# Bias rows in the second slot, half-width tiles in the first chunk, and run-wise evictions with eight output banks in the last stage

## The chip, the cores and the metric

One Trainium2 chip, one of its cores. The metric is device microseconds of one execution, the median of the runs shown. The granted TensorE clock has two levels, written as 1.00 (2.4 GHz) and 0.50 (1.2 GHz) in the profile.

## The reference, cut to what matters

The program chains four residual layers on x (64 sequences, 64 positions, 256 features) and a condition vector per sequence, all in float32:

```
x = x + layer0(x, cond)     # self attention and cross attention to 4 condition tokens, gate, LN, FFN, LN
x = x + rnn(x, cond)        # h = tanh(h @ Wh + x_t @ Wx + b), 64 steps
x = x + lstm(x, cond)       # 64 steps
x = x + layer3(x, cond[:, None, :])
```

In layer 0, with g the condition:

```
g_tokens = (g @ Wg + bg).reshape(B, 4, D)                 # keys and values of the cross attention
gate  = sigmoid(concat(is_ctx, cs_ctx) @ Wgate + bgate)   # is_ctx, cs_ctx after Wo and bo
fused = gate * cs_ctx + (1 - gate) * is_ctx
x = ln(x + fused); x = ln(x + gelu(x @ W1 + b1) @ W2 + b2); return x @ Wout + bout
```

In layer 3 (the kernel's last stage) the taps of the convolution are the condition itself, 64 positions times 64 sequences:

```
conv = conv_b + sum(x_pad[:, k:k + L, :] * conv_w[k, 0] for k in range(K))
proj = conv @ Wp + bp; B_t = softplus(proj[..., :N]); C_t = tanh(proj[..., N:])
u = x @ Ws + bs
state = decay * state + dt * b_t * u_t; y_t = c_t * state     # a scan over the positions
return y @ Wo + bo
```

## The kernel before, in words

The five engines run hand-written queues that meet at semaphores; an instruction waits only where the code says `wait_ge`. Three stages follow each other.

**Layer 0** works in 8 chunks of 8 sequences; a chunk has 4 slots of two sequences (128 rows). Each engine has a function `slot(c, p)` that lists its part of slot p of chunk c. The pair of a slot goes down a pipeline over the later slots: its attention products are projected one slot later (`project`, L1263 to L1267 on TensorE, biased by `add_bias`, L1501 on VectorE), turned and sent up the FFN two slots later (`turn_x1`, L1272; `ff_up`, L1302, whose products ScalarE evicts with `gelu`, L1676), sent down the FFN three slots later (`ff_down`, L1311; added up by VectorE's `add_ff`, L1523, which signals `y_done`), and out after four (`out_proj`, L1320). Inside a slot TensorE issues `scores` (L1200 to L1213), then the parts of earlier pairs, then `transposes` (L1221, L1224), which need VectorE's softmax (`maxima` L1465, `shift` L1472, ScalarE's exponential L1620, `sums` L1479 to L1489), then a piece of the next chunk's keys, queries, values or folded products, then `pv` (L1239) and `ff_up`. The next slot's `scores` wait for ScalarE's copy of the `pv` result (`copy_context`, L1640).

Chunk 0 also sets up constants. `condition` (L1088) multiplies the condition by Wg in 16 matmuls of 128 output rows. In slot 0 TensorE runs `gate_constants` (L1119), `fold_values` (L1152), which VectorE (`fold_copy`, L1443) and ScalarE (L1646) copy out, `value_tile` (L1181) and `bias_rows` (L1129 and L1133): the bias of the projection spread over all 128 rows. VectorE's `bias_rows` (L1433 to L1436) evicts these in the same slot. SyncE sends the folded products through DRAM and loads them back (`load_vw`, L1027); `project` waits for these loads.

**The two scans** run 64 steps each, interleaved. Their matmuls are all one helper, `product` (L470), in pieces of 64 output columns.

**The last stage** (from 908 us on) is: the input products' last steps (`input_rows`, L530), evicted by VectorE's `inputs` (L716); the convolution in 8 parts (`convolve`, L545), each in two banks, evicted by VectorE (L723) and ScalarE (L878); 16 groups of four transposes (`turn_conv`, L597), evicted by `copy_conv` (L762 on VectorE, L887 on ScalarE); the projections to the state inputs and gates (`project_conv`, L608); softplus, drive and scan on VectorE (`softplus` L731, `drive` L736, `scan` L743, read-out L749), with the exponentials and logarithms of the softplus on ScalarE (L864 to L870); and the output rows (`out_rows`, L619 and L626), which add x, transposed, to the product of y with Wo in one bank. TensorE writes 16 output tiles of one bank each, in eight calls of two; VectorE (L754) and ScalarE (L901) copy them out, and SyncE stores each (L461). GpSimd adds the output bias into x (L949) meanwhile.

What sets the order on VectorE at the end is a list written out by hand: `inputs` 0 to 2, the eight evictions with `inputs(3)` behind the fourth, `copy_conv`, then `steps_in` 0 and 1, `states(0)`, `steps_in(2)`, `states(1)`, `steps_in(3)`, `out_copy(0)`, `states(2)`, `out_copy(1)`, `states(3)`, `out_copy` 2 and 3, where `states(j)` is softplus, drive, scan and read-out of quarter j.

## Time and profile before

| what | value |
|---|---|
| median of 3 runs | 978.91 us (978.51 to 981.56) |
| the profiled execution's own time | 981.5 us |
| its span, first to last instruction | 979.5 us |
| mean granted TensorE clock | 0.985 |
| TensorE busy | 936.4 us (96%) |
| VectorE, ScalarE, GpSimd busy | 553.5, 493.0, 207.4 us |
| chain that ended last, by engine | PE 82%, DVE 6%, ACT 3%, issue 3% |

In the profile PE is TensorE, DVE VectorE, ACT ScalarE, POOL GpSimd and SPq the queue of SyncE. A float32 matmul shows as two instructions, a transpose as one. The scans end near 908 us, the last stage takes the other 71 us. The time of the table's second line, not the median, belongs to the trace.

### The profile page before, as it was taken

How to read it: one execution, taken by the hardware profiler on the slowest of the kernel's cores; microseconds unless marked ns; L12 is line 12 of the kernel's file. 1: busy time of each engine (PE TensorE's matmuls, PEld its weight loads, DVE VectorE, ACT ScalarE, POOL GpSimd, SP SyncE). 2: the span in 40 equal slices, each digit the busy share in tenths (PEclk: the TensorE clock that was granted, in tenths of full speed). 3: DMA queues.
4: the chain of work that ended last, by engine and by line, in shares of the span. 5: the costliest groups of instructions: out<-in, count | busy, mean ns of one | idle time of the engine just before them, and what ended most of it. 6: DMA issues, size and time to landing. Idle time of an engine off the chain costs nothing.

```text
span 979.5 us, 33969 instructions
## 1 busy us (share of the span) xinstructions
PE 936.4 (96%) x13716; PEld 801.6 (82%) x13716; DVE 553.5 (57%) x1330; ACT 493.0 (50%) x1206; POOL 207.4 (21%) x329
## 2 busy tenths in 40 slices
PE   9779999999999999999999898999999999999797
PEld 6657878878788878778878777999999999999554
DVE  2665766856766766766766743234344343443655
ACT  1235565565655655646556453444444444443563
POOL 2022222221322222232231222111111111111410
PEclk9879999999999999999999999999999999999998
DMA  9621222221321322122221032112221100000005
GB/s 302 178 66 23 66 66 44 74 65 37 103 46 44 86 43 85 44 43 86 51 56 44 1 87 63 30 42 46 47 43 39 38 13 15 15 14 19 9 1 171
DMA packets 73308, 57.36 MB, mean 59 GB/s; under 512 B 42656, under 2 KB 57888, under 8 KB 73248
## 3 DMA queue, kind: packets, MB, share of 16 engines
q1 hardware_dynamic: 73248, 56.52, 22.2%
q8 instruction: 43, 0.70, 0.3%
q14 instruction: 17, 0.14, 0.0%
HBM read 35.39 MB, written 12.71 MB: 49 GB/s over the span
## 4 chain that ended last, share of the span: by engine, by line
PE 82%; DVE 6%; ACT 3%; issue 3%; POOL 0%; ACTq 0%; DVEq 0%; POOLq 0%
PE psum L470 30%; PE psum L1302 12%; PE psum L1311 10%; PE psum L1162 3%; PE psum L1207 3%; PE psum L1169 2%; PE psum L1181 2%; PE psum L1221 2%; PE psum L1320 2%; PE psum L1263 2%; PE psum L1266 2%; PE psum L1239 2%; PE psum L1272 1%; PE psum L1267 1%; PE psum L1264 1%
## 5 line engine op out<-in xcount | busy, mean ns | idle before, releaser
L470 PEld LDWEIGHTS psum<-arena 128*64 128x64 f32 x7744 | 290.6, 137 | 3.4 <-issue 1.9
L470 PE MATMUL psum<-arena 128*64 128x64 f32 (+1 forms) x7744 | 291.6, 238 | 1.7 <-issue 1.6
L1302 PE MATMUL psum<-arena 128*128 128x128 f32 x1024 | 122.5, 278 | 2.4 <-ACT arena L1646 1.8
L1302 PEld LDWEIGHTS psum<-arena 128*128 128x128 f32 x1024 | 116.7, 192 | 5.6 <-issue 3.4
L1311 PE MATMUL psum<-arena 128*128 128x256 f32 x512 | 118.9, 385 | 0.6 <-ACT arena L1676 0.6
L1311 PEld LDWEIGHTS psum<-arena 128*128 128x128 f32 x512 | 94.6, 190 | 13.6 <-ACT arena L1676 0.8
L1465 DVE TENSOR_REDUCE arena<-psum 128x16 f32<-128x1024 f32 x32 | 39.2, 1224 | 116.0 <-PE psum L1213 116.0
L1676 ACT ACTIVATE arena<-psum,arena 128x128 f32<-128x128 f32 x256 | 71.9, 372 | 26.7 <-PE psum L1302 26.6
L1747 POOL TENSOR_TENSOR arena<-arena 128x256 f32<-128x256 f32 x32 | 23.3, 729 | 287.1 <-DVE arena L1501 287.1
L802 ACT ACTIVATE arena<-psum 128x256 f32<-128x256 f32 x64 | 24.6, 385 | 100.4 <-PE psum L470 100.4
L653 DVE TENSOR_TENSOR arena<-arena 128x128 f32<-128x128 f32 x64 | 18.7, 292 | 86.8 <-ACT arena L802 86.8
L1620 ACT ACTIVATE arena<-arena 128x1024 f32<-128x1024 f32 x32 | 33.8, 1057 | 64.5 <-DVE arena L1472 64.5
L1651 ACT ACTIVATE arena<-arena 128x256 f32<-128x256 f32 x32 | 13.4, 417 | 96.7 <-DVE arena L1501 96.7
L1479 DVE TENSOR_REDUCE arena<-arena 128x16 f32<-128x1024 f32 x32 | 39.0, 1219 | 30.8 <-ACT arena L1620 30.8
L1764 POOL TENSOR_TENSOR arena<-arena 128x1 f32<-128x1 f32 x64 | 38.3, 598 | 76.2 <-DVE arena L1534 76.1
L927 POOL COPY arena<-arena 128x128 f32 (+1 forms) x64 | 27.0, 422 | 114.7 <-DVE arena L681 114.7
L921 POOL COPY arena<-arena 128x256 f32 (+1 forms) x32 | 20.3, 636 | 141.2 <-DVE arena L666 136.8
L1676 ACT ACT_TABLE_LOAD x30 | 38.5, 1283 | 16.6 <-PE psum L1302 16.2
L819 ACT ACTIVATE psum<-arena 128x512 f32<-128x512 f32 (+1 forms) x96 | 45.0, 511 | 0.1
L1221 PE MATMUL psum<-arena 128*128 128x128 f32 x256 | 35.1, 283 | 6.9 <-DVE arena L1485 6.9
L1485 DVE TENSOR_TENSOR arena<-arena 128x1024 f32<-128x1024 f32 x32 | 39.2, 1225 | 1.1
L1239 PEld LDWEIGHTS psum<-arena 128*32 128x32 f32 x1024 | 16.3, 110 | 28.7 <-issue 28.7
(158 smaller groups left out, 1575.4 us busy)
## 6 DMA issues: line engine op xcount, KB each, us to landing
arena<-in_xT SPq DMA_DIRECT2D x16, 512.0 KB, 4.4
vw_dram<-arena SPq DMA_DIRECT2D x32, 256.0 KB, 4.0
arena<-vw_dram SPq DMA_DIRECT2D x64, 128.0 KB, 2.7
arena<-arena SPq DMA_DIRECT2D x64, 64.0 KB, 2.4
arena<-in_x_nat SPq DMA_DIRECT2D x8, 512.0 KB, 4.2
arena<-arena SPq DMA_DIRECT2D x128, 32.0 KB, 2.9
arena<-taps_dram SPq DMA_DIRECT2D x16, 256.0 KB, 3.6
out<-arena SPq DMA_DIRECT2D x16, 256.0 KB, 2.2
```

The costliest lines, as they stand in the source:

```text
L470: x = mm(psum[COLS * c:COLS * c + COLS, bank, at:at + n], w[:, COLS * c:COLS * c + COLS], src, start=False, stop=stop, skip_group_check=True)
L819: return ac(psum[:, bank, 0:n * P].rearrange("p (g b) -> p g b", b=P), rows.unsqueeze(2).broadcast_to([P, n, P]), ACT.Copy)
L1221: pe.transpose(pT_ps[:, i, :], e[:, i * P:(i + 1) * P], ident)
L1239: x = mm(ctx_ps[32 * j:32 * j + 32, g, half * 64:half * 64 + 64], v_bd[:, 2 * p + half, 4 * g + j].rearrange("p h e -> p (h e)"), pT[:, 4 ...
L1302: x = mm(psum[:, 6 + half, j * P:(j + 1) * P], w1[:, k, f * P:(f + 1) * P], x1T[:, k, :], start=k == 0, stop=k == 1)
L1311: x = mm(psum[:, 6, 0:D], hT[:, k, :], w2[:, k, :], start=k == 0, stop=k == FT - 1)
L1465: dve.tensor_reduce(nmax, s3, AX.X, ALU.max).then_inc(nmax_done, 1)
L1479: dve.tensor_reduce(rsum, e3, AX.X, ALU.add).then_inc(rsum_done, 1)
L1485: tt(e3, e3, rinv.unsqueeze(2).broadcast_to([P, H, T]), ALU.mult).then_inc(p_done, 1)
L1620: ac(e, e, ACT.Exp, scale=SCALE).then_inc(exp_done, 1)
L1676: ac(hT[:, f, :], psum[:, 6 + f // 4, f % 4 * P:(f % 4 + 1) * P], ACT.Gelu, bias=cols[:, c0:c0 + 1]).then_inc(gelu_done, 1)
L1764: tt(rstd[:, w:w + 1], ve[:, w:w + 1], neg_half, ALU.pow).then_inc(scaled, 1)
```

## The change

In the first chunk:

- `condition` and `gate_constants` write each output tile as two halves of 64 columns in place of one of 128.
- `bias_rows` moves from slot 0 to slot 1, on TensorE behind `project` and in front of `transposes`, on VectorE behind `sums` and in front of `add_bias`, which now also waits for it.
- In chunk 0 alone (slots 2 and 3) `ff_up` stands in front of `transposes`, no longer behind `pv`.

In the last stage:

- The convolution's evictions walk the sequences outside and the 8 taps inside: they write runs of eight and read the bank in steps of 64 elements. Before, they read the bank in order and wrote with a step of 128 elements (512 bytes).
- VectorE's `inputs` stand behind the evictions 1 to 4, no longer all three in front.
- `out_rows` uses banks 2 to 5 for even quarters and 0, 1, 6, 7 for odd ones, so it waits for the copies of two quarters back; the first odd quarter waits until the last projections are evicted from these banks.
- The read-out multiplication goes from VectorE to GpSimd; on VectorE `steps_in(3)` moves ahead of `states(1)`, and `out_copy(0)` behind `states(2)`.

```diff
+        def row_bank(m):
+            return (2, 3, 4, 5, 0, 1, 6, 7)[m % 8]
...
             def out_rows(j, i):
-                banks = 2 + i, 4 + i
-                pe.wait_ge(o_done[i], 2 * j)
+                if j == 1 and i == 0:
+                    pe.wait_ge(b_done, 4)
+                    pe.wait_ge(ct_done, 4)
+                banks = [row_bank(4 * j + 2 * h + i) for h in range(2)]
+                pe.wait_ge(o_done[i], count(2 * (j - 1)))
...
-            for j in range(3):
-                inputs(j)
             for i in range(8):
                 dve.wait_ge(conv_ps, i + 1)
-                dve.tensor_copy(conv[:, :, 8 * i:8 * i + 8].rearrange("p b d -> p d b"),
-                                psum[:, 2 + 2 * (i % 2), :].rearrange("p (d b) -> p d b", b=B)
+                dve.tensor_copy(conv[:, :, 8 * i:8 * i + 8],
+                                psum[:, 2 + 2 * (i % 2), :].rearrange("p (d b) -> p b d", b=B)
                                 ).then_inc(conv_done[0], 1)
-                if i == 3:
-                    inputs(3)
+                if 0 < i < 5:
+                    inputs(i - 1)
...
-            def read_out(j):
-                dve.wait_ge(scan_done, j + 1)
-                dve.wait_ge(ct_done, j + 1)
-                tt(y3[:, j, :], st3[:, j % 2, :], ct[:, j, :], ALU.mult).then_inc(yy_done, 1)
...
             steps_in(1)
             states(0)
             steps_in(2)
+            steps_in(3)
             states(1)
-            steps_in(3)
+            states(2)
             out_copy(0)
-            states(2)
+            states(3)
             out_copy(1)
-            states(3)
             out_copy(2)
...
-                ac(conv[:, :, 64 + 8 * i:64 + 8 * i + 8].rearrange("p b d -> p d b"),
-                   psum[:, 3 + 2 * (i % 2), :].rearrange("p (d b) -> p d b", b=B), ACT.Copy
+                ac(conv[:, :, 64 + 8 * i:64 + 8 * i + 8],
+                   psum[:, 3 + 2 * (i % 2), :].rearrange("p (d b) -> p b d", b=B), ACT.Copy
                    ).then_inc(conv_done[1], 1)
...
+            for j in range(4):
+                pool.wait_ge(scan_done, j + 1)
+                pool.wait_ge(ct_done, j + 1)
+                apart(pool)
+                pool.tensor_tensor(y3[:, j, :], st3[:, j % 2, :], ct[:, j, :], ALU.mult).then_inc(yy_done, 1)
...
-                        x = mm(psum[:, 3, jk * B:(jk + 1) * B], wg[:, k, jk * P:(jk + 1) * P], condT[:, k, :],
-                               start=k == 0, stop=k == 1)
+                        for h in range(2):
+                            x = mm(psum[64 * h:64 * h + 64, 3, jk * B:(jk + 1) * B],
+                                   wg[:, k, jk * P + 64 * h:jk * P + 64 * h + 64], condT[:, k, :],
+                                   start=k == 0, stop=k == 1)
...
                     value_tile(0, 0)
-                    bias_rows()
...
                 if closed:
                     out_proj(*closed)
+                if first_slot(c, p, 1):
+                    bias_rows()
+                filling = isinstance(c, int) and c == 0
+                if filling and fed:
+                    ff_up(*fed)
                 if opens(c):
                     transposes(c, p)
...
                     pv(c, p)
-                if fed:
+                if fed and not filling:
                     ff_up(*fed)
...
                 dve.wait_ge(f_done, u)
+                dve.wait_ge(row_done, 2)
...
-                if first_slot(c, p, 0):
+                if first_slot(c, p, 1):
                     bias_rows()
```

(`gate_constants` is halved as `condition` is; the copies of the output rows read `row_bank(m)`.)

The next two pairs of pieces show the order on TensorE in the first chunk, before and then with the change; the line numbers of the changed kernel are higher by 4 to 6. First slot 0, from the folded products on: `value_tile` (L1181, L1187), `bias_rows` (L1129, L1133), `transposes` (L1221, L1224 and L1227, L1230), `value_tile` again, `pv`.

```order
L1152 MATMUL psum<-arena 32x512 x16
L1181 MATMUL psum<-arena 128x256 x4
L1129 MATMUL psum<-arena 128x128 x4
L1133 MATMUL psum<-arena 128x256 x4
L1221 MATMUL psum<-arena 128x128 x8
```

```order
L1158 MATMUL psum<-arena 32x512 x16
L1187 MATMUL psum<-arena 128x256 x4
L1227 MATMUL psum<-arena 128x128 x8
```

The eight matmuls of the bias rows are gone from between the value tile and the transposes. They now stand, as L1135 and L1139, in slot 1 behind L1273, the last of `project`:

```order
L1273 MATMUL psum<-arena 128x256
L1135 MATMUL psum<-arena 128x128 x4
L1139 MATMUL psum<-arena 128x256 x4
L1227 MATMUL psum<-arena 128x128 x8
L1230 MATMUL psum<-arena 64x128
L1158 MATMUL psum<-arena 32x512 x16
```

Behind them come slot 1's transposes and the folded products of chunk 1, as before. Second, slot 2, from the last matmul of `project` to the next scores (L1200, L1206); L1162 and L1168 are the next chunk's key tiles, L1302 and L1308 `ff_up`.

```order
L1267 MATMUL psum<-arena 128x256
L1221 MATMUL psum<-arena 128x128 x8
L1224 MATMUL psum<-arena 64x128
L1162 MATMUL psum<-arena 128x512 x2
L1239 MATMUL psum<-arena 32x64 x16
L1302 MATMUL psum<-arena 128x128 x16
L1162 MATMUL psum<-arena 128x512 x2
L1200 MATMUL psum<-mask_r,mask_l 64x512 x4
```

```order
L1273 MATMUL psum<-arena 128x256
L1308 MATMUL psum<-arena 128x128 x16
L1227 MATMUL psum<-arena 128x128 x8
L1230 MATMUL psum<-arena 64x128
L1168 MATMUL psum<-arena 128x512 x2
L1245 MATMUL psum<-arena 32x64 x16
L1168 MATMUL psum<-arena 128x512 x2
L1206 MATMUL psum<-mask_r,mask_l 64x512 x4
```

`ff_up` went from between `pv` and the second key tile to the front of the transposes. Third, VectorE in the last stage, from the second `steps_in` on (L768, L767: `steps_in`; L731, L735: softplus; L736, L740: drive; L743, L747: scan; L749: read-out; L754, L753: `out_copy`):

```order
L768 TENSOR_SCALAR arena<-psum,arena 128x512 x2
L731 SCALAR_TENSOR_TENSOR arena<-arena 128x512
L736 SCALAR_TENSOR_TENSOR arena<-arena 128x512
L743 SCALAR_TENSOR_TENSOR arena<-arena 128x512
L749 TENSOR_TENSOR arena<-arena 128x512
L768 TENSOR_SCALAR arena<-psum,arena 128x512
L731 SCALAR_TENSOR_TENSOR arena<-arena 128x512
```

```order
L767 TENSOR_SCALAR arena<-psum,arena 128x512 x2
L735 SCALAR_TENSOR_TENSOR arena<-arena 128x512
L740 SCALAR_TENSOR_TENSOR arena<-arena 128x512
L747 SCALAR_TENSOR_TENSOR arena<-arena 128x512
L767 TENSOR_SCALAR arena<-psum,arena 128x512 x2
L735 SCALAR_TENSOR_TENSOR arena<-arena 128x512
```

The read-out is gone from behind the scan, and the last two `steps_in` stand together.

## Rows read from the trace of the kernel before

**Rows 1.** windows, 164 to 234 us: each engine's busy us; granted clock; DMA share
```profile
164.00:234.00 70.00, 69.16 (x629) 56.04 (x628) 48.46 (x108) 41.01 (x94) 17.95 (x28) 1.00 0.24 61
```

**Rows 2.** timeline, TensorE, first chunk: start us, busy us, operation, count, idle before
```profile
12.62 3.68 PE L1088 MATMUL psum<-arena 128*128 128x64 f32 x32
...
25.75 1.95 PE L1119 MATMUL psum<-arena 128*128 128x1 f32 x16
...
30.30 3.78 PE L1181 MATMUL psum<-arena 128*128 128x256 f32 x8 [1.53 <-DVE arena L1443]
...
37.31 1.04 PE L1221 MATMUL psum<-arena 128*128 128x128 f32 x8
...
41.48 0.41 PE L1200 MATMUL psum<-mask_r,mask_l 64*64 64x512 bf16 x4 [0.71 <-ACT arena L1640]
...
49.59 1.97 PE L1221 MATMUL psum<-arena 128*128 128x128 f32 x8 [3.69 <-DVE arena L1485]
...
63.95 1.97 PE L1221 MATMUL psum<-arena 128*128 128x128 f32 x8 [3.24 <-DVE arena L1485]
...
65.92 3.62 PE L1162 MATMUL psum<-arena 128*128 128x512 f32 x4
...
70.15 3.84 PE L1302 MATMUL psum<-arena 128*128 128x128 f32 x32
...
75.64 0.41 PE L1200 MATMUL psum<-mask_r,mask_l 64*64 64x512 bf16 x4
...
94.96 0.41 PE L1200 MATMUL psum<-mask_r,mask_l 64*64 64x512 bf16 x4
```

**Rows 3.** timeline, ScalarE and the DMA issues of SyncE (SPq), first chunk
```profile
36.76 6.04 SPq L1027 DMA_DIRECT2D arena<-vw_dram  x8
...
99.16 1.06 ACT L1620 ACTIVATE arena<-arena 128x1024 f32<-128x1024 f32 x1 [0.88 <-DVE arena L1472]
```

**Rows 4.** timeline, TensorE, last step of the scans: pieces of 64 columns
```profile
905.28 2.09 PE L470 MATMUL psum<-arena 128*64 128x64 f32 x64
```

**Rows 5.** one line's view: duration ns min/median/max, first and last start us
```profile
L723 DVE COPY arena<-psum x8: 1002/1340/1373, 915.6 to 927.1; 128x512 f32<-128x512 f32 x8
...
L878 ACT ACTIVATE arena<-psum x8: 1056/1366/1433, 914.5 to 927.1; 128x512 f32<-128x512 f32 x8
...
L1747 POOL TENSOR_TENSOR arena<-arena x32: 724/729/733, 50.9 to 588.7; 128x256 f32<-128x256 f32 x32
```

**Rows 6.** groups by line, 905 to 980 us: busy us, mean ns, idle before
```profile
L545 PE MATMUL psum<-arena 64*64 64x64 f32 x512 | 8.9, 220 | 4.7 <-issue 2.7 <-DVE arena L723 1.4 <-ACT arena L878 0.6
...
L754 DVE COPY arena<-psum 128x512 f32<-128x512 f32 x8 | 5.1, 681 | 2.9 <-PE psum L626 2.9
...
L762 DVE TENSOR_SCALAR arena<-psum,arena 128x256 f32<-128x256 f32 x16 | 7.0, 480 | 2.6 <-PE psum L597 2.6
...
L743 DVE TENSOR_TENSOR_SCAN arena<-arena 128x512 f32<-128x512 f32 x4 | 4.9, 1224 | 0.1
```

**Rows 7.** timeline, last stage, TensorE, ScalarE and VectorE
```profile
918.89 2.08 PE L530 MATMUL psum<-arena 128*64 128x496 f32 x16
...
928.75 8.85 PE L597 MATMUL psum<-arena 128*128 128x128 f32 x64 [1.87 <-ACT arena L878]
...
954.54 1.09 PE L619 MATMUL psum<-arena 128*128 128x128 f32 x8
...
958.00 0.63 ACT L864 ACTIVATE arena<-arena 128x512 f32<-128x512 f32 x1 [2.16 <-DVE arena L768]
...
959.21 1.09 PE L619 MATMUL psum<-arena 128*128 128x128 f32 x8 [2.52 <-DVE arena L754]
...
961.33 0.69 DVE L731 SCALAR_TENSOR_TENSOR arena<-arena 128x512 f32<-128x512 f32 x1 [2.17 <-ACT arena L870]
...
975.51 1.09 ACT L901 ACTIVATE arena<-psum 128x512 f32<-128x512 f32 x2 [3.09 <-PE psum L626]
```

**Rows 8.** windows, 931 to 932 us, columns as in rows 1
```profile
931.00:932.00 1.00, 1.00 (x7) 1.00 (x6) 0.39 (x2) 0.63 (x2) 1.00 (x1) 0.50 0.00 0
```

More of the change, by code:

```diff
@@ L753, in out_copy @@
                 for m in (4 * j, 4 * j + 2):
-                    dve.tensor_copy(out_rows_sb[:, m].rearrange("p q n -> p (q n)"), psum[:, 2 + m % 4, :]
+                    dve.tensor_copy(out_rows_sb[:, m].rearrange("p q n -> p (q n)"), psum[:, row_bank(m), :]
                                     ).then_inc(o_done[0], 1)
@@ L775, in states @@
                 scan(j)
-                read_out(j)
             for n in range(0, 16, 2):
@@ L900, in out_copy @@
                 for m in (4 * j + 1, 4 * j + 3):
-                    ac(out_rows_sb[:, m].rearrange("p q n -> p (q n)"), psum[:, 2 + m % 4, :], ACT.Copy
+                    ac(out_rows_sb[:, m].rearrange("p q n -> p (q n)"), psum[:, row_bank(m), :], ACT.Copy
                        ).then_inc(o_done[1], 1)
@@ L1118, in gate_constants @@
                         for k in range(KT):
-                            x = mm(psum[:, 3, 2 * i + m:2 * i + m + 1], w[:, k, m * P:(m + 1) * P], col(b, k),
-                                   start=k == 0, stop=k == 1)
+                            for h in range(2):
+                                x = mm(psum[64 * h:64 * h + 64, 3, 2 * i + m:2 * i + m + 1],
+                                       w[:, k, m * P + 64 * h:m * P + 64 * h + 64], col(b, k), start=k == 0, stop=k == 1)
                 x.then_inc(cst_ps, 1)
```

## The prediction, made before the changed kernel ran

> **What bounds the kernel now.** I read the windows first. In the middle of layer 0 TensorE is busy 69.16 of 70 us at full clock and VectorE 48.46 [rows 1]: TensorE paces there, so whatever is won ahead of it should arrive at the end. Then the timeline of TensorE in the first chunk, where it does wait: 1.53 us for VectorE before the value tile, 3.69 and 3.24 us before the transposes of slots 1 and 2, for the softmax [rows 2]. The reader should also see the clock there: the same eight transposes take 1.04 us at 37.31 and 1.97 behind those two waits, and the half key tile of four pieces behind the second still takes 3.62. Last, the timeline of the last stage: TensorE waits 1.87 us before the turning transposes, which then meet a granted clock of 0.50, and 2.52 us for VectorE before the second quarter of output rows [rows 7, 8]. Prices are from the groups by line.
>
> A measurement of this kernel can tell about 0.3% (2.9 us) from no change.
>
> **First chunk, step by step.**
>
> *Condition.* 32 pieces of 128 columns take 3.68 us [rows 2]. It becomes 64 pieces of 64; the scans run 64 such pieces, with as many moving columns, in 2.09 us [rows 4]. Its result is waited for, so −1.6 us (0 if the gate weights land late; no wait for them shows).
>
> *Slot 0.* The 16 gate-constant pieces, 1.95 us, become 32 at 2.09/64, 1.06 us. VectorE's own subtractions end about when the folded products behind them do, so of the 0.9 I count 0.3 (ends 0 and 0.9). The bias rows fill the time from the value tile's end (30.30 + 3.78 = 34.08) to the transposes (37.31): 3.2 us leave. But the transposes then run right behind the value tile at the low clock, 1.97 in place of 1.04. Slot 0: −0.3 − 3.2 + 0.9 = −2.6, so −4.2 so far.
>
> *Slot 1.* Scores at 41.48 to transposes at 49.59 is 8.1 us of softmax, with 3.69 idle on TensorE. The 3.2 us of bias rows fit there. What can push them out: `project` waits for loads that SyncE issues from 36.76, eight in 6.04 us [rows 3]; they move only with the folded copies, by 1.9, while scores move by 4.2, so up to 2.3 of the idle time is eaten and the overrun is up to 1.8. On VectorE the three bias operations stand in front of `add_bias`, `copy_pT` and what waits for them (ScalarE's gate and copies behind it, TensorE's folded products): a 512-wide operation is 0.68 [rows 6], two are half as wide, so about 1.5. Against that the transposes and the folded products keep the full clock, 0.9 and some 0.4. I take +0.2 (ends −1.3 and +1.8).
>
> *Slot 2.* From transposes (63.95) to scores (75.64) are 11.7 us. `ff_up` (3.84) goes into the 3.24 gap, but can begin only when ScalarE is through with the exponential (1.06 [rows 3]) and x1, some 1.3 into the gap: 1.9 are left, it overruns by 1.9. Behind the transposes the slot then loses 3.8 of `ff_up`, 0.9 of slow transposes and half of 3.62: 6.5. Net −4.6.
>
> *Slot 3.* 75.64 to 94.96 is full of TensorE work, so moving `ff_up` wins nothing, and it adds a wait: `ff_up` shares bank 6 with `ff_down` and needs `y_done`, which VectorE gives after `project`, `add_bias` and `add_ff`, 1024 elements, 1.36 at 0.68 per 512, with hops 1.6. Behind it on TensorE queue the transposes, the query tiles and `pv`. +1.5 (0 to 1.7).
>
> *First slot of chunk 1.* There `ff_up` is behind `pv` again. Before, the last `gelu` of chunk 0 could begin when half of `ff_up` was out; the other half (1.9) and a value tile (half of 3.78) lay between that and the scores at 94.96, 3.8 us. Now it begins behind `pv`, and only the value tile lies between, 1.9. ScalarE had 0.88 to spare before the exponential [rows 3], so this softmax is 1.0 late. +1.0 (0 to 1.9).
>
> Sum of the first chunk: −1.6 − 2.6 + 0.2 − 4.6 + 1.5 + 1.0 = −6.1.
>
> **Last stage.**
>
> *Convolution.* The evictions take 1.34 us (VectorE) and 1.37 (ScalarE), where a packed copy of as many elements takes 0.68 [rows 5, 6]. VectorE begins its first at 915.6, behind three `inputs`; ScalarE, not held, at 914.5. The unseen price is t, the new eviction: writes in runs of eight, reads stepping 64 elements through the bank, which no row shows. Ends: 0.68, and 1.37 or more if the step costs on reading what it cost on writing. I take 0.7: the only thing between the 0.68 and the 1.34 rows is the write step, and that goes. By the Trainium skill, "SBUF — State Buffer", section "Door 1: The DMA port swizzle (why `[64,N]` ≈ `[32,N]`)", SBUF is reached in lines of 16 bytes, with a penalty at each crossing, and PSUM in lines of 8: the old writes cross each time, which 1.34 against 0.68 bears out, and the new reads would too. By that rule the time is the first rival's, by the rows the forecast's.
>
> With t = 0.7 TensorE paces: from 914.4, seven more convolutions at 8.9/8 = 1.1 [rows 6], 2.08 for the fourth input product [rows 7], then the last eviction 0.7 and a hop of 0.3 (927.1 + 1.37 to 928.75): the turning begins at 925.2 and not at 928.75. −3.6. With larger t VectorE paces, at 914.4 + 8t + four `inputs` of 0.7 + 0.3 = 917.5 + 8t: at 1.37 the gain is 0.3.
>
> *Turning.* 8.85 us at a clock that falls [rows 7, 8]; VectorE's 16 evictions are 7.0 busy [rows 6], so with full clock some 7.5. The wait ahead of it shrinks from 1.87 to about 1: −1.4 (0 if the clock falls all the same).
>
> *Output rows.* One call takes 959.21 − 2.52 − 954.54 = 2.15 us, so eight take 17, and TensorE comes there at 954.54 − 2.1 = 952.4; it now ends at 975.5 [rows 7]. GpSimd's read-out: 256 wide takes 0.73 [rows 5], so 512 between 0.73 and 1.46, I take 1.15 against VectorE's 0.68: the first quarter waits 0.5, later ones are hidden behind two calls. Eight banks remove the 2.52 wait and the low clock behind it; the first odd quarter's new wait, for `steps_in(3)` and the last gate, ends while TensorE is still at the first quarter. What is late next is `out_copy(0)`, behind `states(2)`. Its softplus started at 961.33; ScalarE's logarithm ahead of it comes 2.8 earlier, 2.16 from the wait at 958.00 that the moved `steps_in(3)` ends and 0.68 from the read-out gone ahead of `steps_in(2)`. So 958.5, plus 0.68 + 0.68 + 1.22 for the state and 1.3 for two copies: 962.4. TensorE, after four calls, is there at 952.4 + 0.5 + 8.6 = 961.5: a wait of 0.9. End: 952.4 + 0.5 + 17.2 + 0.9 = 971.0, against 975.5: −4.5 (−2.5 if this wait brings the low clock again).
>
> **The sum.** −6.1 − 3.6 − 1.4 − 4.5 = −15.6. The profiled execution took 981.5 (span 979.5, 2.0 around it), so 965.9; the median of the runs is 978.9, 2.6 less, and there the sum gives **963.3 us**.
>
> **Rivals.**
>
> 1. *The bank's step costs what the write's step did* (t about 1.37): the convolution gives 0.3, not 3.6: 966.6. For it: a strided access is dear on the other side. Against: nothing shows PSUM reads to be so.
> 2. *The clock falls where work was moved to fill waits.* In slots 1 and 2 gaps of 1 to 1.5 us are left (late loads, x1 late). If `ff_up` of slot 2 starts at 1.2 GHz it takes twice 3.84: 967.1. For it: the value tile behind the 1.53 wait ran low too (eight pieces of 256 in 3.78, the rate of four of 512 in 3.62). Against: TensorE has more work between the gaps now than around that tile.
> 3. *Both*: 970.4.
> 4. *The first chunk's lead is lost*, because a loop of the chunks is paced by loads or VectorE after all: 969.4. Against: rows 1.
> 5. *Slower: the strided read is very dear.* VectorE paces the last stage's first part at 917.5 + 8t; the other terms are −12.0, so the kernel breaks even at 8t = 11.25 + 12.0, t = 2.9 us, four times the packed copy, and at t = 4 it takes 987.7. For it only that no row shows such a read.
>
> **Chances.** Forecast 0.49, first rival 0.20, second 0.17, both 0.06, fourth 0.05, fifth 0.03. Faster by over 0.3% takes all but the fifth: 0.95, with 0.02 kept for no change (rivals 3 and 4 together, 976.5) and 0.03 for slower. The range, 959.8 to 970.0: down for a value tile at full clock (−1.9) and no wait in slot 3 (−1.5), up to the second rival and most of both.
>
> **What would show it.** Condition near 2.1 us; slot 1 transposes near 1.04 and without a wait above 1 us; `ff_up` of slot 2 at 3.8 and in front of its transposes; a wait of 1 to 2 us in front of `ff_up` in slot 3; scores of chunk 1 at 87 to 89 us; L727 near 0.7 us; turning without a 0.50 window; one wait of about 1 us among the output rows. Wrong would be: L727 above 1.3, a clock of 0.50 in slot 2, or scores of chunk 1 after 91.

## The result, and the profile after

| | before | with the change |
|---|---|---|
| median, 20 runs each | 979.67 us (976.47 to 982.13) | 976.31 us (972.98 to 978.73) |
| ratio to before | 1 | 0.9965, 95% interval 0.9954 to 0.9977 |
| the profiled execution, its span | 981.5, 979.5 us | 976.15, 974.2 us |
| from the convolution's start to the first projection | 25.3 us | 25.6 us |
| TensorE instructions: matmuls, weight loads | 13716, 13716 | 13764, 13764 |

The change wins 3.4 us of the 15.6 forecast; the median is 6.3 us above the upper end of the range. The profiled executions differ by 5.3 us.

First the timeline of TensorE in the first chunk (start us, busy us, operation, count, idle before), to set beside [rows 2]:

```profile
12.74 2.08 PE L1092 MATMUL psum<-arena 128*64 128x64 f32 x64
...
22.72 0.41 PE L1206 MATMUL psum<-mask_r,mask_l 64*64 64x512 bf16 x4
...
31.30 1.65 PE L1227 MATMUL psum<-arena 128*128 128x128 f32 x8
...
36.08 0.41 PE L1206 MATMUL psum<-mask_r,mask_l 64*64 64x512 bf16 x4 [0.71 <-ACT arena L1651]
...
40.57 2.04 PE L1269 MATMUL psum<-arena 128*128 128x256 f32 x4 [2.86 <-issue]
...
45.82 1.24 PE L1135 MATMUL psum<-arena 128*128 128x128 f32 x8
...
48.63 1.04 PE L1227 MATMUL psum<-arena 128*128 128x128 f32 x8
...
53.98 0.41 PE L1206 MATMUL psum<-mask_r,mask_l 64*64 64x512 bf16 x4 [0.85 <-ACT arena L1651]
...
61.02 3.73 PE L1308 MATMUL psum<-arena 128*128 128x128 f32 x32
64.59 1.04 PE L1227 MATMUL psum<-arena 128*128 128x128 f32 x8
...
69.89 0.41 PE L1206 MATMUL psum<-mask_r,mask_l 64*64 64x512 bf16 x4
...
79.71 3.81 PE L1308 MATMUL psum<-arena 128*128 128x128 f32 x32 [1.73 <-DVE arena L1534]
...
90.54 0.41 PE L1206 MATMUL psum<-mask_r,mask_l 64*64 64x512 bf16 x4
```

L1206 are the scores, which begin a slot. The distances between them are the slots: slot 0 is 13.36 us (17.29 before), slot 1 17.90 (13.62), slot 2 15.91 (20.54), slot 3 20.65 (19.32). Slot 1 is the one far from its forecast, and on the wrong side of it. The reader should see the 2.86 us ahead of the projection (L1269), and its four pieces of 2.04 us behind it, where before they took 1.13. The windows of that stretch (busy us of each engine; granted clock; DMA share and GB/s) give the clock:

```profile
40.00:43.00 3.00, 2.43 (x6) 2.01 (x7) 1.98 (x6) 1.20 (x2) 0.00 (x0) 0.50 0.85 215
43.00:46.00 3.00, 3.00 (x9) 2.37 (x8) 1.85 (x4) 0.00 (x0) 0.00 (x0) 0.50 0.78 297
46.00:49.00 3.00, 3.00 (x21) 2.74 (x20) 0.17 (x1) 0.00 (x0) 0.00 (x0) 0.97 0.00 0
```

The projection runs at 0.50, that is at 1.2 GHz, and takes 5.25 us (40.57 to 45.82) where it took 2.85. In the bias rows behind it the clock comes back; they take 2.81 us. The loads that `project` waits for are issued by SyncE from 35.32 to 40.75 us. VectorE's copy of the bias rows waits 3.94 us for the last of these rows:

```profile
35.32 5.43 SPq L1030 DMA_DIRECT2D arena<-vw_dram  x8
...
48.83 0.69 DVE L1445 COPY arena<-psum 128x512 f32<-128x512 f32 x1 [3.94 <-PE psum L1139]
```

Now the last stage on TensorE, to set beside [rows 7] and the L545 row of [rows 6]:

```profile
902.29 2.08 PE L473 MATMUL psum<-arena 128*64 128x64 f32 x64
...
910.39 1.86 PE L548 MATMUL psum<-arena 64*64 64x64 f32 x112 [2.03 <-issue]
913.37 2.22 PE L548 MATMUL psum<-arena 64*64 64x64 f32 x127 [1.12 <-issue]
917.03 0.50 PE L548 MATMUL psum<-arena 64*64 64x64 f32 x17 [1.44 <-issue]
917.46 2.08 PE L533 MATMUL psum<-arena 128*64 128x496 f32 x16
919.47 3.91 PE L548 MATMUL psum<-arena 64*64 64x64 f32 x221
924.52 0.80 PE L548 MATMUL psum<-arena 64*64 64x64 f32 x35 [1.14 <-issue]
926.21 8.85 PE L600 MATMUL psum<-arena 128*128 128x128 f32 x64 [0.90 <-DVE arena L727]
936.03 13.95 PE L611 MATMUL psum<-arena 128*64 128x512 f32 x64 [0.97 <-DVE arena L761]
```

The lead over before is 2.99 us at the scans' last step (905.28 to 902.29) and 2.54 at the turning (928.75 to 926.21): the convolution won nothing. Yet its evictions became as cheap as forecast, by the view of each one's line (ns min/median/max):

```profile
L727 DVE COPY arena<-psum x8: 681/692/694, 911.6 to 925.4; 128x512 f32<-128x512 f32 x8
...
L876 ACT ACTIVATE arena<-psum x8: 607/624/644, 911.7 to 925.3; 128x512 f32<-128x512 f32 x8
```

No wait for an eviction is left between the convolutions. In its place TensorE stands still with "issue" as the reason: it waits for nothing that the profile shows. The first of the waits, 2.03 us, stands ahead of the convolution (before: 1.87). Behind it the gaps come after 112 rows, after another 127, and after another 17 + 16 + 221 = 254, with 35 rows left; halfway through the 254 no gap shows. A row has a weight load beside it, so 127 rows are 254 instructions.

Last the end: ScalarE's last eviction and SyncE's stores, and windows of the last stage with the DMA share and GB/s in the last two columns:

```profile
959.14 12.20 SPq L464 DMA_DIRECT2D out<-arena  x16
...
968.26 1.08 ACT L899 ACTIVATE arena<-psum 128x512 f32<-128x512 f32 x2 [3.09 <-PE psum L632]
```

```profile
964.00:967.00 3.00, 3.00 (x26) 2.34 (x24) 1.81 (x4) 1.08 (x2) 0.08 (x1) 1.00 0.99 330
967.00:970.00 3.00, 1.19 (x10) 0.69 (x8) 0.46 (x1) 1.08 (x2) 0.00 (x0) 1.00 1.03 344
970.00:973.00 3.00, 0.00 (x0) 0.00 (x0) 0.00 (x0) 0.00 (x0) 0.00 (x0) 0.70 1.01 341
```

From the output rows' start to the last eviction it is now 18.34 us (949.92 to 968.26), before 23.06: 4.7 won. But the last eviction's start is followed by 5.9 us, before 4.0: the stores run against full DMA engines, 344 GB/s, for more than 3 us after the last eviction is done.

The theory to test (**code**): beyond slot 1 and the stores, what took the gain is where TensorE's program lies. The 24 matmuls that the halves of `condition` and `gate_constants` add are 48 rows, 96 instructions (13716 to 13764 in the table), and everything behind them moves by 96 instructions against the places, some 256 apart, where TensorE must wait for more code. The rivals: the evictions still pace; or single executions differ so much that nothing is shown.

### The profile page after: what moved, and what is told of

Its sections match the earlier page's. It is cut to its first block, busy times and chain, and to the rows that moved or that the text cites. A ratio compares the mean times of both kernels' runs of the same rounds, so it can differ in the third digit from the quotient of the medians.

```text
span 974.2 us, 34071 instructions
## 1 busy us (share of the span) xinstructions
PE 931.1 (96%) x13764; PEld 797.7 (82%) x13764; DVE 547.6 (56%) x1326; ACT 488.5 (50%) x1206; POOL 212.9 (22%) x333
## 4 chain that ended last, share of the span: by engine, by line
PE 81%; DVE 5%; issue 4%; ACT 3%; POOL 0%; ACTq 0%; DVEq 0%; POOLq 0%
PE psum L473 30%; PE psum L1308 12%; PE psum L1317 9%; PE psum L1168 2%; PE psum L1213 2%; PE psum L1175 2%; PE psum L1187 2%; PE psum L1269 2%; PE psum L1227 2%; PE psum L1272 2%; PE psum L1326 2%; PE psum L1245 2%; PE psum L1278 1%; PE psum L1270 1%; PE psum L1273 1%
## 5 line engine op out<-in xcount | busy, mean ns | idle before, releaser
L1308 PE MATMUL psum<-arena 128*128 128x128 f32 x1024 | 122.4, 278 | 4.2 <-DVE arena L1534 2.3
L1308 PEld LDWEIGHTS psum<-arena 128*128 128x128 f32 x1024 | 116.8, 192 | 7.7 <-issue 5.6
L1317 PEld LDWEIGHTS psum<-arena 128*128 128x128 f32 x512 | 94.6, 190 | 13.6 <-ACT arena L1687 0.8
L1687 ACT ACTIVATE arena<-psum,arena 128x128 f32<-128x128 f32 x256 | 72.1, 373 | 26.7 <-PE psum L1308 26.5
L1482 DVE TENSOR_TENSOR arena<-psum,arena 128x1024 f32<-128x1024 f32 x32 | 38.9, 1215 | 0.0
```

The costliest lines, as they stand in the source:

```text
L1308: x = mm(psum[:, 6 + half, j * P:(j + 1) * P], w1[:, k, f * P:(f + 1) * P], x1T[:, k, :], start=k == 0, stop=k == 1)
L1317: x = mm(psum[:, 6, 0:D], hT[:, k, :], w2[:, k, :], start=k == 0, stop=k == FT - 1)
L1482: tt(e3, s3, nmax.unsqueeze(2).broadcast_to([P, H, T]), ALU.subtract).then_inc(sub_done, 1)
L1687: ac(hT[:, f, :], psum[:, 6 + f // 4, f % 4 * P:(f % 4 + 1) * P], ACT.Gelu, bias=cols[:, c0:c0 + 1]).then_inc(gelu_done, 1)
```

## The experiments

"The stretch" below is always from the convolution's first matmul to the first projection, as in the table above. Ratios are to before, with the 95% interval. A and B are the two theories of each expectation.

### e1: bias rows right behind the scores

```diff
+                if first_slot(c, p, 1):
+                    bias_rows()
                 if projected:
                     project(*projected)
...
-                if first_slot(c, p, 1):
-                    bias_rows()
```

> The changed kernel with one edit: in slot 1 TensorE runs the bias rows right behind the scores, ahead of the projection (on VectorE they stay where they are). Theory A (late loads and low clock): in the changed kernel the projection waits 2.86 us for the loads of the folded products, the clock falls to 0.50 behind that wait, and projection and bias rows, 5.4 us at half speed, end 4.5 us behind the softmax. The bias rows (3.2 us, 1.6 at full clock) then fill that wait, no wait above 1 us is left, VectorE's bias operations end before the softmax does, and the scores of slot 2 come 3 to 4 us earlier than 53.98, at 50 to 51; span 970 to 971. Rival B (slot 1 is set by the loads themselves, which the low clock only hides): the transposes of slot 1 move by less than 1.6 us, scores of slot 2 at 52.5 or later, span 973 to 974.

Ratio 0.9951 (0.9931 to 0.9971). TensorE in slot 1:

```profile
36.89 0.41 PE L1206 MATMUL psum<-mask_r,mask_l 64*64 64x512 bf16 x4 [0.71 <-ACT arena L1651]
...
38.45 1.16 PE L1135 MATMUL psum<-arena 128*128 128x128 f32 x8
...
41.23 1.10 PE L1269 MATMUL psum<-arena 128*128 128x256 f32 x4
...
51.63 0.41 PE L1206 MATMUL psum<-mask_r,mask_l 64*64 64x512 bf16 x4 [0.77 <-ACT arena L1651]
```

Slot 1 takes 14.74 us in place of 17.90, and its clock stays at 1.00 from 37 to 46 us: A, 3.2 us. The other profiles with the bias rows behind the projection took 16.83 (e12) to 17.80 us (e5), but for e9 and e13, which come below; against them the gain is 2.1 to 3.1. (This execution began its scores 0.6 us later, so the absolute times of the expectation are off by that. Its 1.6 us for the bias rows at full clock is wrong: they took 2.78.) Of the span's 4.8 us, 2.9 came from a shorter stretch, 22.7 us.

### e2: ff_up moved in slot 2 alone

```diff
-                filling = isinstance(c, int) and c == 0
+                filling = isinstance(c, int) and c == 0 and p == 2
```

> The changed kernel with one edit: the move of ff_up ahead of the transposes holds in slot 2 alone, in slot 3 ff_up stands behind pv as in the kernel before. Theory A: the wait of 1.73 us ahead of ff_up in slot 3 goes, and the first softmax of chunk 1 is no longer 0.9 us late, as the last gelu starts earlier; slots 2 and before are unchanged, scores of chunk 1 come about 1.5 us earlier than 90.54 and its second scores about 2 us earlier than 107.66; span 972. Rival B (the wait in slot 3 stands in for one that comes anyway, ahead of the transposes, for the softmax): scores of chunk 1 within 0.5 us of 90.54, span 974.

The wait of 1.73 us is gone; slot 3 takes 19.34 us (20.65) and the first slot of chunk 1 16.19 (17.12): 2.2 us, A. The ratio, 0.9963 (0.9947 to 0.9979), can't tell this from the changed kernel: the trace shows the gain, the times don't resolve it.

### e3: the first output copies ahead of the third state

```diff
-            states(2)
             out_copy(0)
+            states(2)
             states(3)
             out_copy(1)
```

> The changed kernel with one edit: on VectorE the first output copies stand ahead of the third quarter's softplus, drive and scan, where they were before the change against the scan, so that SyncE's stores can start earlier. Theory A (SyncE's 16 stores, 0.76 us each and back to back from 959.1 to 971.3, set the end): they start at about 955.5, SyncE is no longer the last, the span ends about 2.9 us behind the last eviction as it did before the change, at 971 to 972.3. Rival B (the stores are only as late as the copies of the last quarter make them, and the first copies do not matter): span 974, or later by the 1.3 us by which the third quarter's state is delayed.

Ratio 0.997 (0.9953 to 0.9986), and the last eviction's start is still followed by 5.85 us. The stores began at 953.28, earlier than A asked, and yet twelve of the sixteen went back to back from 961.24 at 340 GB/s. A had the cause right (SyncE's stores set the end) and the place wrong: it is the copies of quarter 1, behind `states(3)`, that bunch them. The run of all three edits, below, moves these too.

### e4: the old evictions

> The changed kernel with the convolution's evictions as they were: reads in order, writes with a step of 512 bytes; all else as in the changed kernel. Theory A (TensorE's own gaps, 1.1 to 2.0 us about every 256 instructions, pace the convolution): evictions of 1.34 and 1.37 us in place of 0.69 and 0.62, yet the turning transposes start within 1.2 us of the changed kernel's 926.2; the gaps on TensorE with no wait shown shrink and waits for the evictions take their place. Rival B (the evictions pace the convolution, and their gain was lost elsewhere): the turning starts 3 us or more later, and the span is 3 us longer.

```diff
-                dve.tensor_copy(conv[:, :, 8 * i:8 * i + 8],
-                                psum[:, 2 + 2 * (i % 2), :].rearrange("p (d b) -> p b d", b=B)
+                dve.tensor_copy(conv[:, :, 8 * i:8 * i + 8].rearrange("p b d -> p d b"),
+                                psum[:, 2 + 2 * (i % 2), :].rearrange("p (d b) -> p d b", b=B)
```

(ScalarE's likewise.) The profile speaks for A: the turning starts at 925.92, 15.5 us behind the convolution's start (15.8). The times speak for B: ratio 0.9996 (0.9979 to 1.0013), some 3 us slower than the changed kernel. The profiled execution was the second quickest of twelve. So neither theory, as put, held: evictions do count, and one profile of this stretch is one draw. The next runs go by several.

### e5 and e6: each half of the change alone

The kernel before with the diff's first-chunk part (e5), and with its last-stage part (e6).

> The kernel before with the first chunk's edits alone. Theory A (what the first chunk wins is kept to the end, terms add): the traces of before and of the changed kernel differ by 3.0 us at 160 us and still at 905 us, so the median falls by 2 to 4 us, ratio 0.996 to 0.998, and this with the last stage's edits alone adds up to the 0.9965 of both. Rival B (the lead is lost in the middle of the kernel, and the profiled lead of 3.0 is one of several executions): ratio within 0.0015 of 1.

> The kernel before with the last stage's edits alone. Theory A (the changed kernel's profiled execution is typical: convolution and turning win nothing, output rows 4.7, the end gives back 2.0): the convolution's start to the first projection takes 25 us, as before, and the ratio is 0.997 to 0.9985. Rival B (that execution had longer gaps than most: three sister kernels with the same last stage took 22.2 to 22.7 us there against 25.6): 22 to 23 us there, and the ratio is 0.993 to 0.996.

The first chunk's edits alone don't help: 1.0013 (0.9995 to 1.0031), though the profile has the 3 us lead at the scans' last step (902.20 against 905.28). They are lost behind it: 18.0 us to the turning and 11.0 more to the projection (15.5 and 9.8 before), a stretch of 28.9. The last stage's edits alone give 0.9961 (0.9944 to 0.9977), all that both give together, with a stretch of 21.2 us and, behind the wait at its start, one gap of 0.27:

```profile
916.05 5.54 PE L548 MATMUL psum<-arena 64*64 64x64 f32 x256 [1.88 <-issue]
921.53 2.08 PE L533 MATMUL psum<-arena 128*64 128x496 f32 x16
923.53 2.46 PE L548 MATMUL psum<-arena 64*64 64x64 f32 x141
926.26 1.96 PE L548 MATMUL psum<-arena 64*64 64x64 f32 x115 [0.27 <-issue]
929.13 7.18 PE L600 MATMUL psum<-arena 128*128 128x128 f32 x64 [0.90 <-DVE arena L727]
```

So the halves don't add, and the first chunk's edits spoil a stretch 850 us behind them.

### e7 and e7b: half the code in the convolution

```diff
-                for j in range(8):
+                for j in range(0, 8, 2):
...
-                            x = mm(psum[64 * c:64 * c + 64, 2 + 2 * (i % 2) + r, j * B:(j + 1) * B],
-                                   toeplitz[64 * r:64 * r + 64, d, :], x3r[64 * r:64 * r + 64, d, :],
+                            x = mm(psum[64 * c:64 * c + 64, 2 + 2 * (i % 2) + r, j * B:(j + 2) * B],
+                                   toeplitz[64 * r:64 * r + 64, d, :],
+                                   x3r[64 * r:64 * r + 64, d:d + 2, :].rearrange("p d b -> p (d b)"),
```

> The changed kernel with half as many matmuls in the convolution, each with twice the columns: two taps share the weights of the first, so a part of the computation is changed (every second tap is multiplied by its neighbour's matrix). Theory A (TensorE's gaps without a wait, about every 256 instructions, pace the convolution now that the evictions take 0.69): half the instructions, half the gaps; from the convolution's start to the turning's 11 to 12.5 us, against 15.8 in the changed kernel and 14.0 to 14.6 in its sisters; TensorE's idle time there with no wait shown under 2 us beside the one at its start. Rival B (the evictions or the streaming pace it): 14 us or more.

> As the kernel with half as many matmuls in the convolution (the same part of the computation is changed), and with the old evictions: reads in order, writes with a step of 512 bytes. Theory A (code and evictions are two limits of about the same height, and a faster eviction is worth its full price only when TensorE's gaps are gone): VectorE paces, from the convolution's start to the turning's 14.5 to 15.5 us, about as with the old evictions and all matmuls (15.5), 3 us over the kernel with half the matmuls and the new evictions. Rival B (evictions don't matter): within 1 us of that kernel.

```profile
909.05 3.96 PE L548 MATMUL psum<-arena 64*64 64x128 f32 x128 [2.04 <-issue]
912.94 2.07 PE L533 MATMUL psum<-arena 128*64 128x496 f32 x16
914.95 4.28 PE L548 MATMUL psum<-arena 64*64 64x128 f32 x128
920.17 7.18 PE L601 MATMUL psum<-arena 128*128 128x128 f32 x64 [0.95 <-DVE arena L728]
```

As many columns in half the instructions: 11.1 us, no gap, ratio 0.9891 (0.9867 to 0.9915). These two kernels multiply every second tap by its neighbour's matrix, so they are no replacement for the changed one. All six times of e7 lie within 1.2 us of each other, where the changed kernel's twenty spread over 5.8; that the gaps make this spread is not shown, as the seven of e7b, without gaps too, lie 4.5 us apart. With the old evictions (e7b) it is 13.6 us and 0.9937 (0.9914 to 0.996): a little quicker than expected, 2.5 us behind the new ones. Without gaps the evictions are worth 2.5 us; the gaps are a second limit of about the same height.

### e9, e10 and e11: the code moved by warm-up matmuls

```diff
-            for bank in range(3):
-                mm(psum[:, bank, :], thin.broadcast_to([P, P]), thin.broadcast_to([P, CN]), start=True, stop=True)
+            for n in range(43):
+                mm(psum[:, n % 3, 0:35], thin.broadcast_to([P, P]), thin.broadcast_to([P, 35]), start=True,
+                   stop=True)
```

(e9: the changed kernel; e10: the first chunk's edits alone; e11: the kernel before, with 27 of 56 columns.)

> The changed kernel with the 3 warm-up matmuls of 512 columns at TensorE's very start replaced by 43 of 35 columns (their results are never read), so that the 24 added matmuls of the first chunk and these 40 make 64 more than before, 256 instructions. Theory A (the halves of condition and gate constants shift all later code by 96 instructions, and with it the places where TensorE waits for code in the convolution): the gaps without a wait leave rows 111 and 239 of the first half and 94 and 221 of the second and fall where they did before, at row 141 of the second half; convolution start to turning start 12.5 to 13.5 us, as with the last stage's edits alone (13.1), ratio 0.992 to 0.9945. Rival B (the position of the code has no part in it): gaps at the changed kernel's places, 14 to 16 us, ratio 0.9965 within 0.0015.

> The kernel before with the first chunk's edits alone and the same 40 added warm-up matmuls. Theory A (code position): the 3 us of the first chunk, which that kernel without them lost again in the convolution and the turning (18.0 and 11.0 us there against 15.5 and 9.8), now show: 15 to 16 us from the convolution's start to the turning's, ratio 0.996 to 0.998. Rival B: ratio 1.0013 within 0.0015, as without them.

> The kernel before, nothing else changed, with the 3 warm-up matmuls replaced by 27 of 56 columns: 24 more, as many as the change adds in the first chunk. Theory A (code position): the first chunk as before, and the convolution and the turning 2 to 4 us longer, with TensorE's gaps at rows 111 and 239 and 94 and 221; ratio 1.002 to 1.0045. Rival B: ratio within 0.0015 of 1.

As a measurement of time these failed: the small matmuls took 216 to 218 ns a row, 18.6 and 11.8 us in all against 4.8 to 5.0 for the three, and the ratios are 1.0086, 1.0114 and 1.0136. The places of the gaps went as A said: at row 141 of the second half in e9 and in e10; at rows 112 and 239, then 94 and 221, in e11. And the stretch takes 22.3 us in e9, 23.3 in e10, 29.1 in e11.

### e12, e13 and e14: the code moved inside a wait

```diff
+            def idle_code(n, at):
+                pe.wait_ge(cst_done, 2)
+                for t in range(n):
+                    h, k, m = t % 2, t // 2 % KT, t // 4 % 2
+                    mm(psum[64 * h:64 * h + 64, 3, at:at + 1], w_is[:, k, m * P + 64 * h:m * P + 64 * h + 64],
+                       col("bv_is", k), start=True, stop=True)
...
                     fold_values(0)
+                    idle_code(26, 300)
                     value_tile(0, 0)
...
+                if first_slot(c, p, 1):
+                    idle_code(14, 400)
                 if projected:
                     project(*projected)
```

(e12: the changed kernel as it is; e13: with this; e14: the kernel before with 24 ahead of the value tile only.)

> The changed kernel again, nothing edited, beside the next three on the same chip. Both theories: ratio 0.9965 within 0.0015. From the convolution's start to the first projection 22 to 26 us (25.6 in its first profile, 22.2 to 22.7 in three kernels with the same last stage), gaps without a wait at rows 111 or 112, 239, 94 and 221.

> The changed kernel with 40 one-column matmuls whose results nobody reads: 26 ahead of the value tile in slot 0, where TensorE waits about 2 us, and 14 ahead of the projection in slot 1, where it waits 2.9 us. With the 24 of the change they make 256 instructions. Theory A (the place of the code counts): gaps in the convolution where the kernel before has them (row 141 of the second half), 21 to 22.5 us from its start to the first projection, and 1 to 4 us less than the changed kernel, ratio 0.9925 to 0.9955. Rival B (it does not): the changed kernel's places or its length, ratio 0.9965 within 0.0015.

> The kernel before with 24 one-column matmuls whose results nobody reads, ahead of the value tile in slot 0, where TensorE waits 1.5 us (they take some 0.8 us for 24). They shift all later code by 96 instructions as the change does. Theory A: nothing changes in the first chunk by more than 0.5 us, yet convolution and turning take 28 to 29 us against 25.3, and the ratio is 1.002 to 1.005. Rival B: 24 to 26 us, ratio within 0.0015 of 1.

On one chip: e12 0.9974 (0.996 to 0.9988), e13 0.994 (0.9925 to 0.9954), e14 1.0062 (1.004 to 1.0085). Matmuls that compute nothing make the changed kernel 4.2 us faster (977.17 to 972.93) and fewer of them make the kernel before 6 to 7 us slower, more than A asked, though its first chunk ends 0.9 us earlier (94.10 us). Not all of that is the place of the code: of the 5.4 us by which e14's profiled span is longer, 3.8 are the stretch and 2.1 a low clock at the change of stages, which other executions of the same code have or lack (last section). The rows of e13, then of e14:

```profile
909.52 5.63 PE L548 MATMUL psum<-arena 64*64 64x64 f32 x256 [1.97 <-issue]
915.08 2.08 PE L533 MATMUL psum<-arena 128*64 128x496 f32 x16
917.08 2.46 PE L548 MATMUL psum<-arena 64*64 64x64 f32 x141
920.50 1.96 PE L548 MATMUL psum<-arena 64*64 64x64 f32 x115 [0.96 <-issue]
923.37 7.18 PE L600 MATMUL psum<-arena 128*128 128x128 f32 x64 [0.91 <-DVE arena L727]
```

```profile
914.97 4.71 PE L545 MATMUL psum<-arena 64*64 64x64 f32 x192 [1.88 <-issue]
...
922.36 0.50 PE L545 MATMUL psum<-arena 64*64 64x64 f32 x17 [1.15 <-issue]
...
931.10 0.80 PE L545 MATMUL psum<-arena 64*64 64x64 f32 x35 [1.68 <-issue]
```

e13 has its gap at row 141, as e6 and e9; e14 at 239 and 221 rows, as the changed kernel. One part of e13's gain is not the code: slot 0 takes 2.0 us more, so the loads land earlier against the scores of slot 1, the 14 matmuls fill what is left of the projection's wait, the clock stays up there, and slot 1 takes 13.87 us. Both slots together take 29.21 us, 1.2 less than in e12. The stretch in all profiles, us:

| | code as in before | code 96 instructions on |
|---|---|---|
| old evictions | 25.3 (before), 23.3 (e10) | 28.9 (e5), 29.1 (e11), 29.2 (e14), 25.3 (e4) |
| new evictions | 21.2 (e6), 22.3 (e9), 22.0 (e13), 22.0 (e15) | 25.6 (after), 26.5 (e12), 25.1 (e8), 22.7 (e1), 22.2 (e2), 22.3 (e3) |

Means 24.3, 28.1, 21.9 and 24.1 us: the evictions are worth 2.4 to 4.0, the shift costs 2.2 to 3.8. In the changed kernel they cancel. Each number is one execution, and the profiled ones of e1 to e4 were 1.6 to 3.8 us quicker than the medians of their kernels, so theirs may be short for these kernels: the means agree in direction, the sizes are rough.

### e8 and e15: the repairs together

The edits of e1 and e2, and on VectorE (e8):

```diff
+            out_copy(0)
             states(2)
-            out_copy(0)
+            out_copy(1)
             states(3)
-            out_copy(1)
```

e15 is e8 with the 40 idle matmuls of e13.

> The changed kernel with three edits together: the bias rows right behind the scores of slot 1, ff_up moved in slot 2 alone, and on VectorE the output copies again ahead of the next quarter's softplus, drive and scan (copies of quarter 0 ahead of states(2), of quarter 1 ahead of states(3)). Theory A (the pieces add): 3.2 us from slot 1, 2.2 from slot 3 and the first slots of chunk 1, and 1.5 to 2.5 at the end, where SyncE's stores otherwise bunch at 343 GB/s and set the end: 6.5 to 8 us under the changed kernel, ratio 0.988 to 0.9905. Rival B (most of it is lost again on the way): ratio 0.992 or more.

> The kernel with the three edits together (bias rows first, ff_up moved in slot 2 alone, output copies first) and the 40 one-column matmuls. Theory A: 1 to 4 us under the same without them, ratio 0.9865 to 0.9895. Rival B: 0.9903 within 0.0015, or up to 1 us more, as the 14 matmuls no longer have a wait of 2.9 us to fill.

e8: 0.9903 (0.9881 to 0.9925), at the upper end of A. From the start of the output rows to the span's end it takes 21.6 us, the changed kernel 24.3: the stores are spread, and the DMA engines are full only from 959 us on, where they were from 964 to 973 in a span 8 us longer.

```profile
956.00:959.00 3.00, 3.00 (x26) 2.29 (x26) 2.38 (x3) 1.04 (x2) 1.28 (x1) 1.00 0.69 229
959.00:962.00 3.00, 3.00 (x24) 2.07 (x24) 1.29 (x2) 0.04 (x1) 0.00 (x0) 1.00 1.03 343
```

e15: **965.22 us, 0.9859 (0.984 to 0.9878)**, the best kernel of the study, 11 to 12 us below the changed one.

## Why the prediction was wrong, by its own steps

| term | forecast | trace |
|---|---|---|
| condition | −1.6 | −1.5 |
| slot 0 | −2.6 | −3.9 |
| slot 1 | +0.2 (−1.3 to +1.8) | +4.3 |
| slot 2 | −4.6 | −4.6 |
| slot 3 | +1.5 | +1.3 |
| first slot of chunk 1 | +1.0 | +0.9 |
| convolution | −3.6 | +0.3 |
| turning | −1.4 | 0.0 |
| output rows | −4.5 | −4.7 |
| behind the last eviction | not counted | +2.0 |

The first six sum to −3.5, of which 3.0 are left at the scans. With that the column gives −5.4, the two profiles −5.3; the medians −3.4, because the profiled execution of before lay 1.8 us above the median of its 20 runs and that of after at it.

*Slot 0* won more because the clock was up for a part of the first value tile (a mean of 0.63, before 0.50: 3.10 us, before 3.78) and of the transposes (0.61: 1.65 us, not the forecast 1.97), and because the bias rows had stood there for 3.4 us, not 3.2.

*Slot 1 failed.* The prediction had seen that the loads move by less than the scores and let up to 2.3 us of the idle time be eaten; the wait was 2.86. It had not made the next step: that the clock can fall behind such a wait, and then the projection takes 2.4 us more. The transposes begin 12.55 us behind the scores, before 8.11: 2.9 for the later projection, 2.4 for its clock and 2.8 for the bias rows, less the 3.7 that were idle. The forecast had this overrun at up to 1.8, and of the 1.3 us that it counted back behind the transposes 0.2 showed. The second rival named just this mechanism, for slots 1 and 2, and priced it in slot 2; there the clock fell in the projection (4 pieces in 1.92 us) and was back for `ff_up` (3.73 us). Bias rows put ahead of the wait (e1) give 2.1 to 3.2 us back. What the clock alone is worth, two other runs show: e9 and e10 have the same first chunk and the same wait ahead of the projection, and only in e10 does the clock fall.

```profile
56.16 1.10 PE L1269 MATMUL psum<-arena 128*128 128x256 f32 x4 [2.17 <-issue]
```

That is e9, where slot 1 takes 14.44 us, within the forecast's bounds. In e10 the four pieces take 2.04 us behind 2.18 of wait, and the slot 17.21: 2.8 us for the clock.

*Slots 2 and 3* and the first slot of chunk 1 came out by the steps as written, but for the low clock in slot 2's projection, which took the place of the wait forecast ahead of `ff_up` (1.28 us in e13, at full clock); e2 shows the last two.

*The convolution failed*, not by its price: t is 0.69 and 0.62 us where 0.7 was taken, so the first rival is out, and so is the fifth. By the Trainium skill's rule ("SBUF — State Buffer", section "Door 1: The DMA port swizzle (why `[64,N]` ≈ `[32,N]`)"), as the prediction carried it over to the new reads in steps of 64 elements, they would have stayed near 1.37; the trace disagrees. What failed is the sentence "TensorE paces" at 1.1 us a convolution: TensorE stood still for 3.7 us in three gaps (1.12, 1.44 and 1.14) that the sum did not hold, and they ate the 3.6 forecast. The L545 row in [rows 6] showed 2.7 us of idle time under "issue", 1.87 of it ahead of the first matmul and 0.84 in one such gap; the prediction took the busy time from that row and let this pass. With half the instructions (e7) the stretch is 19.3 us, 6.1 less than before's profile, where convolution and turning were forecast to win 5.0.

*The turning* kept 8.85 us in the profiled execution and again in e12 (8.84); with the code back in place (e6, e13) it took 7.18, the 1.7 us forecast as 1.4. In e1, e2, e3 and e8 it took 7.18 too, so its low clock goes with the gaps only loosely.

*The output rows* went as forecast, with its two waits (0.55 and 0.81 us) where it had put them. What was not in the sum is what lies behind them: sixteen stores in 12.2 us in place of 18.4 are more than the DMA engines take at once. The prediction moved `out_copy(0)` behind a state and asked only whether TensorE would wait for it, not which transfers it holds back.

The measured 976.31 us lies beside the 976.5 that the prediction gave for rivals 3 and 4 together; that is luck, as the evictions' price was right and most of the first chunk's lead (3.0 of 3.5 us) lasted to the end of the scans.

What stays open: why the same code in the last stage takes a stretch of 22 us in one execution and 26 in another (after and its sisters), and why the clock falls behind one wait and not behind another as long. That the shift by 96 instructions costs time is shown by e13 and e14, that it moves the gaps by e9 to e14; that the gaps are waits for code is the reading that fits their distance, the instruction queue's packets (below) and e7, and no run changed the way that code is loaded.

## What to carry to other kernels

Where a trace shows gaps with no releaser at even distances in straight code, count instructions between them before pricing anything else there: work that TensorE issues in short pieces has a limit of its own, and adding instructions anywhere ahead moves it. When work is moved to fill a wait, put it in front of what waits, since what stood behind the wait ran at half clock in most of the executions here. When output is produced faster, sum the bytes of the last stores against the rate at which they go, and keep the evictions spread.

## What the runs showed of the hardware

**Code, by this reading, comes in blocks.** The queue named instruction moves single packets of 0.02 MB; in the changed kernel there is one in each of the windows that begin at 911.0, 914.6, 918.4 and 922.2 us (0.2 us wide), 3.6 to 3.8 apart. The gaps end at 913.37, 917.03 and 924.52: each 2.3 to 2.4 behind the start of such a window. The DMA view of 911 to 914 us:

```profile
q8 instruction: 1, 0.02, 2.4%
```

Two gaps' ends in a row are 3.66 us apart, in e12 3.67, while TensorE runs the 127 rows between them in 2.2. With the old evictions 128 rows take about 3.5 us anyway (913.23 to 916.69 in before), and most of the wait is hidden. By the Trainium skill, "Runtime: NRT & Kernel Launch", section "🔬 Instruction fetch mechanics", the sequencer fetches the next block of 16 KiB, 256 instructions, while it runs the current one, and a crossing is mostly hidden. The trace agrees with the block's size (254 counted instructions from one gap to the next); the crossing is hidden only where the rows of a block last long enough, and 1.1 to 1.8 us showed at each gap of the changed kernel (after and e12).

**The clock at the change of stages.** Between layer 0 and the scans TensorE waits 1.56 us, and the 48 rows behind it take 2.45 us in before and after but 4.54 in e14, where 610 to 620 us has a granted clock of 0.66. Some 2 us come and go there from one execution to the next: the changed kernel, e3 and e4 have the same code up to that place and take 2.45, 4.44 and 2.45 us, and e6, with before's code up to there, takes 4.53.

**Short warm-up matmuls.** Their rows, with 128 weight columns read from one broadcast column, took 217 ns each (e9, e11), whatever the 35 or 56 moving columns; 64 columns of a real weight with one moving column took 34 to 49 (L1125 in slot 0; the idle matmuls of e13). That the broadcast is the reason is not shown: the eight rows of 512 columns behind them, with real weights, were slow too, 6.04 us in e9 against 3.59 in the changed kernel, and began there 0.85 us apart, as the rows of the three long warm-up matmuls do in before, though the granted clock of e9 reads 1.00 from the start to 25 us.
